# A recurrent two-tower network: bias openings and the features' share of 1a, made for two steps at once

**Profiler page.** The page is one execution under the profiler, slowest core; times in us unless marked ns, Lnnn a source line. Parts: engine busy times, 40 slices in busy tenths (PEclk is TensorE's granted clock), DMA queues, the critical chain, the costliest instruction groups (busy, mean ns, idle before and its releaser), DMA issues.

```text
span 505.9 us, 31431 instructions; the slowest of 8 cores (504.4 to 505.9 us)
## 1 busy us (share of the span) xinstructions
PE 501.3 (99%) x13836; PEld 476.8 (94%) x13836; DVE 340.2 (67%) x1417; ACT 333.1 (66%) x1732; POOL 12.0 (2%) x19
## 2 busy tenths in 40 slices
PE   8999999999999999999999999999999999999997
PEld 6999999999999999999999999999999999999997
DVE  5766667767667666677676676666666766766662
ACT  3666666666666666666666666666666666666665
POOL 8100000000000000000000000000000000000000
PEclk9999999999999999999999999999999999999999
DMA  2000000000000000000000000000000000000000
GB/s 61 12 4 3 5 4 10 5 3 4 5 5 4 10 5 4 5 5 3 4 5 11 4 3 5 4 4 5 9 4 6 4 4 4 4 4 5 5 3 3
DMA packets 1311, 3.19 MB, mean 6 GB/s; under 512 B 356, under 2 KB 1093, under 8 KB 1173
## 3 DMA queue, kind: packets, MB, share of 16 engines
q1 hardware_dynamic: 1030, 1.19, 0.9%
q10 hardware_dynamic: 146, 0.01, 0.0%
HBM read 1.16 MB, written 0.03 MB: 2 GB/s over the span
## 4 chain that ended last, share of the span: by engine, by line
PE 98%; DMA 1%; ACT 0%; issue 0%; SPq 0%; DVE 0%; ACTq 0%
PE ps_path L493 19%; PE ps_1a L493 17%; PE ps_2b L493 15%; PE ps_head L493 13%; PE ps_2a L493 13%; PE ps_1b L493 12%; PE ps_out L493 10%; DMA hidden_w<-hidden 1%; ACT res L293 0%; SPq L226 0%; SPq L225 0%; PE ps_path L521 0%; DVE in_w L400 0%; PE ps_path L522 0%; ACT l_head L293 0%
## 5 line engine op out<-in xcount | busy, mean ns | idle before, releaser
L437 DVE TENSOR_TENSOR most_in<-sigma,minus_ring 128x32 f32<-128x32 f32 x254 | 48.9, 193 | 108.4 <-ACT sigma L325 108.4
L293 ACT ACTIVATE l_1a<-ps_1a 128x32 f32<-128x32 f32 (+1 forms) x255 | 50.3, 197 | 46.2 <-PE ps_1a L493 40.2
L493 PE MATMUL ps_1b<-l_1a,hidden_w 128*64 128x32 f32 (+1 forms) x1020 | 77.4, 231 | 0.0
L493 PE MATMUL ps_2a<-res,hidden_w 128*64 128x32 f32 (+1 forms) x1020 | 76.8, 230 | 0.2
L493 PE MATMUL ps_2b<-res,identity 128*64 128x32 f32 (+1 forms) x1020 | 73.5, 223 | 0.0
L493 PE MATMUL ps_out<-l_head,sized_w 128*64 128x32 f32 (+1 forms) x1020 | 72.8, 222 | 0.3 <-ACT l_head L293 0.3
L493 PE MATMUL ps_1a<-sigma,sized_w 128*64 128x32 f32 x1016 | 72.4, 221 | 0.0
L293 ACT ACTIVATE res<-ps_1b 128x32 f32<-128x32 f32 (+1 forms) x255 | 50.3, 197 | 33.5 <-PE ps_1b L493 23.4
L493 PE MATMUL ps_1a<-most_in,sized_w 128*64 128x32 f32 x1016 | 72.2, 221 | 0.0
L493 PE MATMUL ps_head<-res,hidden_w 128*64 128x32 f32 (+1 forms) x1020 | 70.7, 218 | 0.2
L442 DVE SCALAR_TENSOR_TENSOR f_in<-most_in,pos_size,rest_in 128x32 f32<-128x32 f32 x254 | 64.0, 252 | 9.0
(11 more groups left out here) (115 smaller groups left out, 1197.8 us busy)
## 6 DMA issues: line engine op xcount, KB each, us to landing
hidden_w<-hidden SPq DMA_DIRECT2D x5, 128.0 KB, 3.6
x_all<-x SPq DMA_DIRECT2D x4, 78.0 KB
x_all<-x SPq DMA_DIRECT2D x2, 32.0 KB, 2.6
x_all<-x SPq DMA_DIRECT2D x1, 52.0 KB
out<-delta SPq DMA_DIRECT2D x3, 8.0 KB
in_w<-inputs SPq DMA_DIRECT2D x1, 32.0 KB, 1.6
x_all<-x SPq DMA_DIRECT2D x1, 26.0 KB
columns_sb<-columns ACTq DMA_DIRECT2D x1, 6.0 KB, 1.8
```

What stands on the lines that cost most here:

```text
L293: return act.activation(dst, src, ACT.Prelu, bias=0.0, scale=1.0, alpha=NEG)
L437: dve.tensor_tensor(half(most_in, which), of, half(ring(minus_ring, k), which), ALU.max)\
L493: last = pe.matmul(dst[at:at + TILE, :], w[:, at:at + TILE], src, start=start, stop=True, skip_group_check=True)
```

**Starting point.**

| | before |
|---|---|
| median of 3 runs | 507.14 us (506.75 to 507.81) |
| profiled execution, its own time | 507.62 us |
| its span on the slowest core | 505.9 us (the cores: 504.4 to 505.9) |
| granted TensorE clock, mean of a core | 0.999 to 1.0 |
| TensorE products busy | 501.3 us, 99% of the span |
| TensorE weight loads busy | 476.8 us, 94% |
| VectorE busy | 340.2 us, 67% |
| ScalarE busy | 333.1 us, 66% |

**Reference program.**

```python
def _leaky(x): return jnp.where(x >= 0, x, 0.2 * x)
def _tower(x, w_in, b_in, blocks):
    h = _leaky(x @ w_in + b_in)
    for w1, b1, w2, b2 in blocks:                 # two blocks, 128x128
        h = _leaky(_leaky(h @ w1 + b1) @ w2 + b2 + h)
    return h
def step(prev_delta, xk):
    fk, k = xk                                    # fk: 12 features of a row
    d = jnp.where(k == 0, fk[:, 3], prev_delta)
    fk = fk.at[:, 3].set(d)
    fe = _tower(fk[:, :4], fw_in, fb_in, flat_blocks)
    pe = _tower(fk[:, 4:], pw_in, pb_in, path_blocks)
    h = _leaky(jnp.concatenate([fe, pe], axis=-1) @ cw1 + cb1)
    delta = jax.nn.sigmoid(h @ cw2 + cb2)[:, 0]
    return (delta, delta)                         # 128 steps, one after the other
```

**Modification.** The spread biases become 128 columns wide. Each bank has two regions of 64 columns, taken by even and odd steps in turn, and one 128-column product opens both. For 2b, head and out this is in even steps (step 1 is opened alone), for 2a at the end of odd steps (for the next two), for the features' share of 1a in odd steps (for the next two). 1b has no opening in the loop.

```diff
-        zs = z_1a, z_1b, z_2a, z_2b, z_head, z_out = [b[:, 0:ROWS] for b in banks]
+        z_1a, z_1b, z_2a, z_2b, z_head, z_out = ([b[:, i * ROWS:(i + 1) * ROWS] for i in range(2)] for b in banks)
+        both = {"z_1a": banks[0][:, 0:2 * ROWS], "z_2a": banks[2][:, 0:2 * ROWS], "z_2b": banks[3][:, 0:2 * ROWS],
+                "z_head": banks[4][:, 0:2 * ROWS], "z_out": banks[5][:, 0:2 * ROWS]}
...
-                pool.tensor_scalar(bias[name], ones[:, 0:ROWS], column[SPREAD[name]], None, ALU.mult)\
+                pool.tensor_scalar(bias_of_two[name], ones[:, 0:2 * ROWS], column[SPREAD[name]], None, ALU.mult)\
...
-                leaky(half(dst, which), half(src, which)).then_inc(s_done[which], 1)
+                leaky(half(dst, which), half(src[k % 2], which)).then_inc(s_done[which], 1)
...
+            def open_for(k, name, z, of):
+
+                if k == 1:
+                    open_bias(z[1], of)
+                elif k % 2 == 0:
+                    product(both[name], "identity", bias_of_two[of])
...
-                onto(half(z_1a, which), "sigma_1a", half(slot(k), which))
+                onto(half(z_1a[k % 2], which), "sigma_1a", half(slot(k), which))
...
-                onto(half(dst, which), name, half(src, which)).then_inc(s_done[which], 1)
+                onto(half(dst[k % 2], which), name, half(src, which)).then_inc(s_done[which], 1)
...
-                open_bias(z_2b, "bias_2b")
+                open_for(k, "z_2b", z_2b, "bias_2b")
                 most_share(k, "B")
...
-                open_bias(z_head, "bias_head")
+                open_for(k, "z_head", z_head, "bias_head")
...
                 pe.wait_ge(s_kept, k)
-                open_bias(z_out, "bias_out")
+                open_for(k, "z_out", z_out, "bias_out")
...
-                if k + 1 < STEPS:
-                    product(z_1a, "x_1a", x_of(k + 1))
+                if k + 1 < STEPS and k % 2 == 1:
+                    wait_x(k + 3)
+                    product(both["z_1a"], "x_1a", x_of(k + 1, 2))
                 layer_on(k, "A", z_out, "cw2_signed", s_l_head, l_head, s_out)
...
-                    open_bias(z_2a, "bias_2a")
+                    open_for(k + 1, "z_2a", z_2a, "bias_2a")
```

More of the change, by code:

```diff
@@ L120, in build @@
         ones, identity = sb("ones", [HID, HID]), sb("identity", [HID, HID])
-        spread = sb("spread", [HID, len(SPREAD) * ROWS])
-        bias = {n: spread[:, i * ROWS:(i + 1) * ROWS] for i, n in enumerate(SPREAD)}
+        spread = sb("spread", [HID, len(SPREAD) * 2 * ROWS])
+        bias_of_two = {n: spread[:, i * 2 * ROWS:(i + 1) * 2 * ROWS] for i, n in enumerate(SPREAD)}
+        bias = {n: b[:, 0:ROWS] for n, b in bias_of_two.items()}
         weight["identity"], weight["ones"] = identity[:, :], ones[:, :]
@@ L208, in build @@
         pair = {(layer, first + i): (layer, first, steps) for layer, first, steps in order for i in range(steps)}
-        first_flat = ((z_head, f_in), (z_1a, l_1a), (z_1b, res1), (z_2a, l_2a), (z_2b, res2), (z_head, l_head))
-        first_path = ((z_2b, p_in, None), (z_out, p_mid, "pr1_b1"), (z_head, p_res1, "pr1_b2"), (z_1a, p_mid, "pr2_b1"),
-                      (z_1b, p_res2, "pr2_b2"))
+        first_flat = ((z_head[0], f_in), (z_1a[0], l_1a), (z_1b[0], res1), (z_2a[0], l_2a), (z_2b[0], res2), (z_head[0], l_head))
+        first_path = ((z_2b[0], p_in, None), (z_out[0], p_mid, "pr1_b1"), (z_head[0], p_res1, "pr1_b2"), (z_1a[0], p_mid, "pr2_b1"),
+                      (z_1b[0], p_res2, "pr2_b2"))
         block = ctx.enter_context(nc.Block())
@@ L324, in next_sigma @@
                     act.wait_ge(s_out[which], k)
-                act.activation(half(slot(k + 1), which), half(z_out, which), ACT.Sigmoid, bias=0.0)\
+                act.activation(half(slot(k + 1), which), half(z_out[k % 2], which), ACT.Sigmoid, bias=0.0)\
                    .then_inc(s_delta[which], 1)
             def keep(k):
-                act.activation(delta[:, k * ROWS:(k + 1) * ROWS], z_out[0:1, :], ACT.Sigmoid, bias=0.0,
+                act.activation(delta[:, k * ROWS:(k + 1) * ROWS], z_out[k % 2][0:1, :], ACT.Sigmoid, bias=0.0,
                                scale=sign[0:1, :]).then_inc(s_kept, 1)
@@ L570, in sigma_share @@
                 pe.wait_ge(s_delta[which], k)
-                onto(half(z_1a, which), "sigma_1a", half(slot(k), which))
+                onto(half(z_1a[k % 2], which), "sigma_1a", half(slot(k), which))
             def most_share(k, which):
                 pe.wait_ge(s_most_in[which], k)
-                onto(half(z_1a, which), "most_1a", half(most_in, which)).then_inc(s_1a[which], 1)
+                onto(half(z_1a[k % 2], which), "most_1a", half(most_in, which)).then_inc(s_1a[which], 1)
             def layer_1b(k, which):
                 pe.wait_ge(s_f_in[which], k)
-                product(half(z_1b, which), "identity", half(f_in, which))
+                product(half(z_1b[k % 2], which), "identity", half(f_in, which))
                 pe.wait_ge(s_l_1a[which], k)
-                onto(half(z_1b, which), "fr1_w2", half(l_1a, which)).then_inc(s_1b[which], 1)
+                onto(half(z_1b[k % 2], which), "fr1_w2", half(l_1a, which)).then_inc(s_1b[which], 1)
             def layer_on(k, which, dst, name, s_src, src, s_done):
                 pe.wait_ge(s_src[which], k)
-                onto(half(dst, which), name, half(src, which)).then_inc(s_done[which], 1)
+                onto(half(dst[k % 2], which), name, half(src, which)).then_inc(s_done[which], 1)
             def first_flat_layer(m, name):
@@ L610, in _ @@
             pe.wait_ge(s_spread_a, 1)
-            open_bias(z_1a, "bias_1a")
+            open_bias(z_1a[0], "bias_1a")
             first_path_layer(1, "pr1_w1", True)
@@ L614, in _ @@
             pe.wait_ge(s_spread_a, 2)
-            open_bias(z_1b, "bias_1b")
+            open_bias(z_1b[0], "bias_1b")
             first_flat_layer(1, "fr1_w1")
@@ L622, in _ @@
             pe.wait_ge(s_flat, 1)
-            onto(z_1b, "identity", f_in[:, :])
+            onto(z_1b[0], "identity", f_in[:, :])
             first_flat_layer(2, "fr1_w2")
@@ L627, in _ @@
             pe.wait_ge(s_spread, 1)
-            open_bias(z_2a, "bias_2a")
+            open_bias(z_2a[0], "bias_2a")
             first_flat_layer(3, "fr2_w1")
@@ L636, in _ @@
             pe.wait_ge(s_spread, 2)
-            open_bias(z_2b, "bias_2b")
+            open_bias(z_2b[0], "bias_2b")
             pe.wait_ge(s_flat, 3)
-            onto(z_2b, "identity", res1[:, :])
+            onto(z_2b[0], "identity", res1[:, :])
             pe.wait_ge(s_path0, 3)
             pe.wait_ge(s_spread, 3)
-            open_bias(z_head, "bias_head")
+            open_bias(z_head[0], "bias_head")
             path_layer(("x_w_T", 0, 1))
@@ L653, in _ @@
             pe.wait_ge(s_flat, 4)
-            open_bias(z_2a, "bias_2a")
+            open_bias(z_2a[1], "bias_2a")
             path_layer(("2a", 1, 1))
@@ L657, in _ @@
             pe.wait_ge(s_flat, 5)
-            onto(z_head, "cw1_flat", res2[:, :])
+            onto(z_head[0], "cw1_flat", res2[:, :])
             pe.wait_ge(s_path0, 2)
             pe.wait_ge(s_spread, 4)
-            open_bias(z_out, "bias_out")
+            open_bias(z_out[0], "bias_out")
             pe.wait_ge(loaded["cw1_path"], 16)
             pe.wait_ge(s_path0, 5)
-            onto(z_head, "cw1_path", ring(p_res2, 0)).then_inc(s_flat_mm, 1)
+            onto(z_head[0], "cw1_path", ring(p_res2, 0)).then_inc(s_flat_mm, 1)
             path_layer(("x_1a", 0, 1))
@@ L668, in _ @@
             pe.wait_ge(s_flat, 6)
-            onto(z_out, "cw2_signed", l_head[:, :]).then_inc(s_out0, 1)
+            onto(z_out[0], "cw2_signed", l_head[:, :]).then_inc(s_out0, 1)
             pe.wait_ge(s_path0, 4)
             wait_read(pe, ("x_1a", 0, 1))
-            product(z_1a, "x_1a", x_of(1))
+            product(z_1a[1], "x_1a", x_of(1))
             pe.wait_ge(s_sized, 2)
@@ L689, in _ @@
                 layer_on(k, "A", z_2a, "fr2_w1", s_res1, res1, s_2a)
-                onto(half(z_2b, "A"), "identity", half(res1, "A"))
+                onto(half(z_2b[k % 2], "A"), "identity", half(res1, "A"))
                 layer_1b(k, "B")
-                open_bias(z_head, "bias_head")
+                open_for(k, "z_head", z_head, "bias_head")
                 planned(k, AFTER_1B_B)
@@ L701, in _ @@
                     pe.wait_ge(s_path_leaky, leaky_number[pair["2b", k]] + 1)
-                onto(z_head, "cw1_path", ring(p_res2, k))
+                onto(z_head[k % 2], "cw1_path", ring(p_res2, k))
                 layer_on(k, "A", z_head, "cw1_flat", s_res2, res2, s_head)
-                onto(half(z_2b, "B"), "identity", half(res1, "B"))
+                onto(half(z_2b[k % 2], "B"), "identity", half(res1, "B"))
                 pe.wait_ge(s_kept, k)
-                open_bias(z_out, "bias_out")
+                open_for(k, "z_out", z_out, "bias_out")
                 planned(k, AFTER_RES1_B)
```

(5 more changed lines are left out.)

**Forecast.** The prediction took the two halves' chains of latency as the bound, not TensorE's throughput. A walk through two steps gave 63 pairs x 0.27 = 17 us slower, so 524 us, with 512 to 531 us in 8 of 10 cases.

**Effect.** New time over old: 1.0528, so slower.

| | before | after |
|---|---|---|
| median | 507.45 us (4 runs) | 533.94 us (4 runs, 533.73 to 534.27) |
| ratio to before | | 1.0528, 95% interval 1.0513 to 1.0543 |
| profiled execution: its time, its span | 507.62, 505.9 us | 533.98, 532.3 us |
| two steps in the trace | 7.73 us | 8.16 us |
| TensorE products busy | 501.3 us | 525.6 us |

What follows compares the result with a forecast made beforehand.

Steps and rivals of the forecast that it cites:

- The bound: In both halves: chains of latency set the time, 0.61 us a link, with TensorE's fillers fitted into the gaps.
- No return in the step without openings: In the step with no opening: the link still takes 0.61 us and the saved TensorE slot becomes a wait.
- Which products are delayed: Head's double opening falls on both halves, 2b's delays B's 1a, 1a's delays A's out, 2a's the sigma share.
- The sum, 63 pairs x 0.27 us = 17 us: Over the loop's 63 pairs of steps: 0.25 to 0.3 us more each, together 17 us slower.
- The openings' own delay: In each pair of steps: double openings standing before ready products, 0.09 us longer each, cost some 0.25 to 0.3 us.
- the prediction's two slots: On TensorE, start to start: 0.15 us for a 64-column opening, 0.24 us for a 128-column product.

**Why the direction was right and the size too small.**

The change makes the kernel 26.5 us slower (ratio 1.0528) because the double openings delay the two halves' chains of dependent operations, which set the step, and the TensorE time saved in the other step becomes waiting. Without the second wait that the change also brings, the double openings alone cost 22.4 us (ratio 1.0442); the second wait costs the rest, some 4 us (4.4 us by the ratios, 4.0 us by the medians).

**The bound: right.** The prediction took each half's chain of latency as the bound, from a link (a product, its leaky ReLU, the next product) of 0.61 us with 0.05 us between a result and its use, against a chain of waits that gives TensorE 98%. With the four bias openings of 2a, 2b, head and out left out of the kernel before, some 4 x 0.145 x 127 = 74 us of products, it took 508.7 us beside 507.5 and the step stayed at 3.86 us. So freed TensorE time is worth nothing here. The Trainium skill, Perfetto Trace Analysis, section Identifying the Most-Contended Engine, says that the busy share of products is not a good measure of how near TensorE is to its roofline, since they are pipelined, and names two others, one of them the busy share of weight loads. The trace agrees on the products: they were busy for 501.3 us with the openings and for 500.4 us without. On the weight loads the measurement decides: they were busy for 94% of the span, and when that fell to 90% (476.8 to 453.9 us) no time came back. Neither share told the bound; the gap between a result and its use did. In the trace of the kernel before it is 0.05 us at sigma's product, 1b, 2a, 2b, head and out of both halves, in every step from 60 to 480 us (from the operand's end to the load of the weights that multiply it).

**No return in the step without openings: right.** With only 2b and head doubled, the step that holds them took 4.05 us and the one without 3.86 us, as long as with single openings.

**Which products are delayed: right for the head, 2b and 1a, incomplete for out, without effect for 2a.** The prediction named what each double opening holds up. With the whole change, 2b of half A in an even step starts 0.29 us after its operand's end (253.86 to 254.15), behind the double opening of head; in the kernel before it was 0.11 us. In the same step 1a of half B starts 0.21 us after its operand most_in ends, behind the double opening of 2b; before it was 0.11 us. With out, 1a and 2a doubled alone, out of half A starts 0.21 us after its operand's end, behind 1a's opening, where it was 0.10 us. The sigma product waits 0.17 us behind 2a's, where it was 0.10 us, but that costs nothing in this trace: the product after it, with most_in, has its weights loaded 0.06 us after its operand's end (254.16 to 254.22). For the double opening of out the prediction named no product. It holds up 2b of half B, as this even step of the changed kernel shows (timeline):

```profile
254.79 0.20 ACT L297 ACTIVATE l_2a<-ps_2a 128x32 f32<-128x32 f32 x1
...
254.96 0.42 PE L497 MATMUL ps_out<-spread,identity 128*64 128x128 f32 x4
...
255.20 0.26 PE L497 MATMUL ps_2b<-l_2a,hidden_w 128*64 128x32 f32 x4
```

From the operand's end to the product it is 0.21 us here (254.99 to 255.20), in the kernel before 0.07 us (255.12 to 255.19). Doubling 2b and head alone cost 11.1 us, doubling out, 1a and 2a alone 10.9 us; the sum, 22.0 us, is nearly what the five cost together, 22.4 us. The two regions as such cost nothing: with them but single openings the kernel took 507.58 us beside 507.54.

**The sum, 63 pairs x 0.27 us = 17 us: the step that failed.** A pair of steps lost 0.43 us in the trace (7.73 to 8.16 us). One term of the sum was too small, and one was missing.
- The openings' own delay, put at 0.27 us a pair, was 0.36 us: 22.4 us in 63 pairs, and 8.08 instead of 7.73 us a pair in the trace without the second wait. A part of this lies in the slots, the times from one product's start to the next one's. The prediction read 0.15 us for 64 columns and 0.24 us for 128 from two rounded rows, 0.09 us more for a double opening. The openings in the traces take 0.144 and 0.248 us to the start of the product behind them, so each double opening holds TensorE 0.104 us longer. An estimate, from a walk through both steps product by product with the traces' 0.115 us for 32 columns, 0.605 us for a link and 0.835 us from out over VectorE to the product with most_in: some 16 us with the prediction's two slots, some 21 us with those of the traces, of which the double opening of out makes 5 us and that of 2a nothing. What makes up the rest of the 22.4 us stays open.
- A second wait was overlooked. The line that waits for the stored delta stayed in every step, but in odd steps the opening of out that carried it was gone, so it fell on 2b of half B, beside that product's own wait. There the weights were loaded 0.11 us after the operand's end instead of 0.05 us, though the delta had long been made. With the line taken only where out is opened, the kernel took 529.9 us, a ratio of 1.0442 for 1.0528: some 4 us. The Trainium skill, Perfetto Trace Analysis, section Identifying Dependency Chains, says that an instruction that waits on several engines may have a separate semaphore instruction put ahead of it for the further conditions. No row here shows such an instruction; what the rows show is the delay of 0.06 us each time.

**What to carry to other kernels.**

Before counting saved engine time, look at the gap between a result and the product that uses it. Where it is as small at every link as here (0.05 us), suspect the chain as the bound, whatever the busy share says, and test it by leaving the filler out altogether (one run). In an in-order queue fitted around two chains, merging two short fillers into one long one can lose though it is cheaper in sum, as it did here: the long one meets a ready operand, and the gap it leaves returns nothing. When an instruction is taken out of a queue, see where the wait that it carried goes.

**What the runs showed of the hardware that was not expected.**

- A second wait on a product on the chain, for something made 1.9 us before, delayed its weight load by 0.06 us (0.11 against 0.05 us after the operand's end).
- TensorE's granted clock fell at the end of the kernel, where the path tower's products had stopped. With the four openings left out, the last of these products started at 492.6 us, and the clock was 1.00 (2.4 GHz) until 498.6 us and 0.50 (1.2 GHz) from there on. The last windows of that kernel:

```profile
479.00:492.00 13.00, 12.90 (x302) 11.52 (x304) 8.11 (x36) 8.48 (x45) 0.00 (x0) 1.00 0.02 4
492.00:498.60 6.60, 6.46 (x144) 5.45 (x140) 2.87 (x13) 4.11 (x22) 0.00 (x0) 1.00 0.01 4
498.60:505.50 6.90, 4.69 (x70) 4.12 (x68) 0.61 (x3) 2.81 (x15) 0.00 (x0) 0.50 0.01 3
```

By the starts of ScalarE's delta, that kernel's last pair of steps took 8.91 us, where the pairs between the first and the last took 7.71 to 7.72 us. These 1.2 us are as much as the kernel is slower by than the kernel before, though the profile is of one run. In the changed kernel the clock was 0.51 for the last 3.9 of 532.3 us, and its last pair took 8.44 instead of 8.16 us; in the kernel before it was 1.00 until 504.7 of 505.9 us. No run separates why it fell earlier in one than in the other.
